# Four buffers instead of two in two edge stages of a graph network: scatter indices and finished rows in the source-ordered stage, gathered rows, near rows and indices in the first gate

## What was changed

In the first gate `ends`, `src_i` and the semaphores of their transfers become four, the loop is rewritten on `over_ring`, the near rows are loaded five blocks ahead instead of four, the gathers are issued five ahead instead of two, and the indices are written six ahead instead of five. `same`, `ends_t`, `gate`, `pay`, `out` stay two. In the source-ordered stage `put_i`, `out` and the scatter semaphores become four; its loop and its order stay.

```diff
 # first_gate
-        ends = [ph.sb(f"ends{s}", [P, G, P + 2]) for s in (0, 1)]
+        ends = [ph.sb(f"ends{s}", [P, G, P + 2]) for s in range(4)]
-        src_i = [ph.sb(f"src_i{s}", [P, G], I32) for s in (0, 1)]
+        src_i = [ph.sb(f"src_i{s}", [P, G], I32) for s in range(4)]
...
 # SyncE
-            def step(n, i, s, first, last):      # near(n+4), near_same(n+3), store(n), far_same(n+3)
+            def step(t):
+                load_near(t.ahead(5))
+                load_near_same(t.ahead(3))
+                store(t.ahead(-1))
+                load_far_same(t.ahead(2))
...
 # GpSimd
-                if not fresh(n):
-                    pool.wait_ge(turned, n - 1)
-                    pool.wait_ge(located, n - 1)
+                if not t.fresh(4):
+                    pool.wait_ge(turned, t.n - 3)
+                    pool.wait_ge(located, t.n - 3)
...
-            def step(n, i, s, first, last):
-                if there(n + 2, BLOCKS):
-                    rows_of(n + 2, s)
+            def step(t):
+                rows_of(t.ahead(5))
...
 # ScalarE
-                if not fresh(n):
-                    act.wait_ge(gathered[s], 64 * i)
+                if not t.fresh(4):
+                    act.wait_ge(gathered[t.s], 64 * t.i)
...
-                    copy(*ahead(n, i, s, 2))
-                    open_gate(*ahead(n, i, s, 2))
-                    locate(*ahead(n, i, s, 3))
-                    index(*ahead(n, i, s, 5))
+            def step(t):
+                index(t.ahead(6))
+                locate(t.ahead(2))
+                copy(t.ahead(2))
+                open_gate(t.ahead(2))
...
 # source_sums
-        out = [ph.sb(f"out{s}", [P, G, D]) for s in (0, 1)]
+        out = [ph.sb(f"out{s}", [P, G, D]) for s in range(4)]
+        put_i = [ph.sb(f"put_i{s}", [P, G], I32) for s in range(4)]
...
 # VectorE, place (finish alike)
-                s = t.slot(2)
+                s = t.s
                 dve.wait_ge(kept, t.n + 1)
-                if not t.fresh(2):
-                    dve.wait_ge(scattered[s], 64 * t.use(2))
+                if not t.fresh(4):
+                    dve.wait_ge(scattered[s], 64 * t.i)
```

More of the change, by code:

```diff
@@ L1874, in first_gate @@
         v, out = ([ph.sb(f"{n}{s}", [P, G, D]) for s in (0, 1)] for n in ("v", "out"))
-        src_i = [ph.sb(f"src_i{s}", [P, G], I32) for s in (0, 1)]
+        src_i = [ph.sb(f"src_i{s}", [P, G], I32) for s in range(4)]
         (indexed, located, turned, copied, spread, produced, gated, paid, summed, carried, mixed, finished, chain
          ) = ph.sems("indexed located turned copied spread produced gated paid summed carried mixed finished chain")
-        gathered, near_in, near_same, far_same, stored = ([ph.sem(f"{n}{s}") for s in (0, 1)] for n in (
-            "gathered", "near_in", "near_same", "far_same", "stored"))
+        gathered, near_in = ([ph.sem(f"{n}{s}") for s in range(4)] for n in ("gathered", "near_in"))
+        near_same, far_same, stored = ([ph.sem(f"{n}{s}") for s in (0, 1)] for n in ("near_same", "far_same", "stored"))
         block = ph.ctx.enter_context(nc.Block())
@@ L1888, in _, with load_near @@
         def _(sp):
-            def load_near(n, i, s):
-                if not fresh(n):
-                    sp.wait_ge(turned, n - 1)
-                    hold(sp, ph.passed)
-                run = st["x1_run"][bass.ds(back(n) * P, P)].rearrange("p (t w) -> p t w", t=G)
-                sp.dma_start(ends[s][:, :, 0:D], run[:, :, 0:D]).then_inc(near_in[s], 16)
-            def load_near_same(n, i, s):
-                if not fresh(n):
-                    sp.wait_ge(spread, n - 1)
+            def load_near(t):
+                if not t.inside(BLOCKS):
+                    return
+                if not t.fresh(4):
+                    sp.wait_ge(turned, t.n - 3)
+                    hold(sp, ph.passed)
+                run = st["x1_run"][bass.ds(back(t.n) * P, P)].rearrange("p (t w) -> p t w", t=G)
+                sp.dma_start(ends[t.s][:, :, 0:D], run[:, :, 0:D]).then_inc(near_in[t.s], 16)
@@ L1899, in load_near_same, with load_far_same @@
+            def load_near_same(t):
+                if not t.inside(BLOCKS):
+                    return
+                s = t.slot(2)
+                if not t.fresh(2):
+                    sp.wait_ge(spread, t.n - 1)
                     hold(sp, ph.passed)
-                sp.dma_start(same[s][0:D, :], st["same_next"][bass.ds(back(n), 1)].broadcast_to([D, BLOCK])
+                sp.dma_start(same[s][0:D, :], st["same_next"][bass.ds(back(t.n), 1)].broadcast_to([D, BLOCK])
                              ).then_inc(near_same[s], 16)
-            def load_far_same(n, i, s):
-                if not fresh(n):
-                    sp.wait_ge(summed, n - 1)
+            def load_far_same(t):
+                if not t.inside(BLOCKS):
+                    return
+                s = t.slot(2)
+                if not t.fresh(2):
+                    sp.wait_ge(summed, t.n - 1)
@@ L1906, in load_far_same @@
                     hold(sp, ph.passed)
-                sp.dma_start(same[s][D:P, :], st["same_next"][bass.ds(back(n), 1)].broadcast_to([D, BLOCK])
+                sp.dma_start(same[s][D:P, :], st["same_next"][bass.ds(back(t.n), 1)].broadcast_to([D, BLOCK])
                              ).then_inc(far_same[s], 16)
-            def step(n, i, s, first, last):
[L1911 to L1915, removed]
-                hold(sp, ph.passed)
-                sp.dma_start(run_rows(st["h1_tab"], back(n)), flat(out[s][:])).then_inc(stored[s], 16)
-                if there(n + 3, BLOCKS):
-                    load_far_same(*ahead(n, i, s, 3))
@@ L1921, in _, with store @@
[L1921 to L1926, removed]
+            def store(t):
+                if not t.inside(BLOCKS):
+                    return
+                s = t.slot(2)
+                sp.wait_ge(finished, t.n + 1)
+                hold(sp, ph.passed)
+                sp.dma_start(run_rows(st["h1_tab"], back(t.n)), flat(out[s][:])).then_inc(stored[s], 16)
@@ L1927, in _ @@
+            def step(t):
[3 more added lines that the diff above has]
+                load_far_same(t.ahead(2))
+            over_ring(sp, BLOCKS, step, 4, 5, 6)
+            store(At(BLOCKS - 1, (BLOCKS - 1) // 4, (BLOCKS - 1) % 4, 4))
             for s in (0, 1):
@@ L1931, in _, with rows_of @@
         def _(pool):
-            def rows_of(n, s):
-                pool.wait_ge(indexed, n + 1)
-                if not fresh(n):
-                    pool.wait_ge(turned, n - 1)
-                    pool.wait_ge(located, n - 1)
-                gather_rows(nc, [(ends[s][:, q, D:P + 2], q) for q in range(G)], st["x1_tab"], src_i[s], gathered[s],
-                            ph.passed)
-            def step(n, i, s, first, last):
-                if there(n + 2, BLOCKS):
-                    rows_of(n + 2, s)
-            rows_of(0, 0)
-            rows_of(1, 1)
-            over_pairs(pool, BLOCKS, step)
+            def rows_of(t):
+                if not t.inside(BLOCKS):
+                    return
+                pool.wait_ge(indexed, t.n + 1)
+                if not t.fresh(4):
+                    pool.wait_ge(turned, t.n - 3)
+                    pool.wait_ge(located, t.n - 3)
+                gather_rows(nc, [(ends[t.s][:, q, D:P + 2], q) for q in range(G)], st["x1_tab"], src_i[t.s],
+                            gathered[t.s], ph.passed)
+            def step(t):
+                rows_of(t.ahead(5))
+            over_ring(pool, BLOCKS, step, 4, 5, 6)
         @block.vector
@@ L1950, in _, with spread_near @@
             steps = Steps(dve, chain, 1)
[L1952 to L1960, removed]
+            def spread_near(t):
+                if not t.inside(BLOCKS):
+                    return
+                s = t.slot(2)
+                dve.wait_ge(turned, t.n + 1)
+                dve.wait_ge(near_same[s], 16 * (t.use(2) + 1))
+                if not t.fresh(1):
+                    dve.wait_ge(spread, t.n)
+                if not t.fresh(2):
+                    dve.wait_ge(mixed, t.n - 1)
+                before = 0.0 if t.fresh(1) else ends_t[1 - s][0:D, 0:1]
@@ L1961, in spread_near, with weigh @@
                 nc.vector.tensor_tensor_scan(ends_t[s][0:D, ::-1], same[s][0:D, ::-1], turn_b[s][0:D, ::-1], before,
                                              ALU.mult, ALU.add).then_inc(spread, 1)
[L1964 to L1967, removed]
+            def weigh(t):
+                if not t.inside(BLOCKS):
+                    return
+                s = t.slot(2)
+                dve.wait_ge(gated, t.n + 1)
+                if not t.fresh(2):
+                    dve.wait_ge(summed, t.n - 1)
@@ L1968, in weigh, with add_up @@
                 nc.vector.tensor_tensor(pay[s][D:P, :], gate[s][D:P, :], gate_b[s][D:P, :], ALU.mult
                                         ).then_inc(paid, 1)
[L1971 to L1977, removed]
+            def add_up(t):
```

(141 more changed lines are left out.)

15 lines of the change are left out of this document (3 added, 12 removed).

## What the kernel has to compute

```python
# layer 1, twice (the first gate is the first of the two)
msg = jax.nn.sigmoid(k[dst] + q[src]) * v[src]
agg = jax.ops.segment_sum(msg, dst, num_segments=num_nodes)
h = relu((agg + x @ Ws + b) @ Wl1 + bl1)
...
# layer 2 (the source-ordered stage closes it): softmax over the edges of a source
ex = jnp.exp(qk - seg_max[row])
alpha = ex / (seg_sum[row] + 1e-16)
aggr = jax.ops.segment_sum(alpha[:, :, None] * msg_j, row, num_segments=N).reshape(N, HID)
out = ssp(node_attr @ cen_w + cen_b + aggr) @ out_w + out_b      # ssp(x) = softplus(x) - log 2
x = layernorm(x + layernorm(out) * ln_g + ln_b)
```

## The kernel as it stood

| what | value |
|---|---|
| median of three runs | 8247.72 us |
| profiled execution, its own time | 8248.95 us |
| span of its trace | 8246.3 us |
| granted TensorE clock, mean | 0.699 |
| first gate, first to last gather issue | 2895.6 to 3520.8 us |
| source-ordered stage, first to last scatter issue | 5124.9 to 6460.3 us |
| GpSimd waits for `ga_src_i` of ScalarE | 120.7 us in 73 waits |
| VectorE waits at `ab_put_i` for the scatter's DMA | 329.5 us in 91 waits |
| VectorE, ScalarE, GpSimd busy in 5100 to 6461 us | 900.0, 814.4, 846.4 us |
| VectorE, ScalarE, GpSimd, TensorE busy in 2895 to 3525 us | 407.1, 152.7, 421.7, 385.3 us |

### Its profile

How to read it: one execution, slowest core, us unless ns; L and a number is a source line. 1 busy time by engine, 2 the same in 40 slices (tenths; PEclk the granted TensorE clock), 3 DMA queues, 4 the chain that set the end, 5 groups by cost and what they waited for, 6 DMA issues and landing times. The chain is left out here.

```text
span 8246.3 us, 107745 instructions
## 1 busy us (share of the span) xinstructions
PE 4162.5 (50%) x17071; PEld 2938.0 (36%) x17071; DVE 5414.0 (66%) x10345; ACT 3836.2 (47%) x9961; POOL 5164.6 (63%) x5069
## 2 busy tenths in 40 slices
PE   1000767771455556666665664555555577722222
PEld 1000555551333334434444443232232455522222
DVE  5112888887699856678878886666666666633333
ACT  0001666661699922256656665666665444411110
POOL 0674777775776166655557775666666555577777
PEclk9999887885677756655557776666666778755555
DMA  1122444441344344444445553111111355522222
GB/s 42 21 24 43 142 144 147 147 149 48 110 128 133 100 97 104 101 102 107 107 105 139 137 137 87 46 48 46 47 47 46 109 176 171 170 67 61 59 57 54
DMA packets 939840, 784.59 MB, mean 95 GB/s; under 512 B 537276, under 2 KB 684973, under 8 KB 939415
## 3 DMA queue, kind: packets, MB, share of 16 engines
q1 hardware_dynamic: 782968, 603.04, 24.8%
q0 software_dynamic: 156800, 180.84, 10.6%
HBM read 499.87 MB, written 294.03 MB: 96 GB/s over the span
## 5 line engine op out<-in xcount | busy, mean ns | idle before, releaser
L1007 POOL DMA_INDIRECT ab_two<-att_rows,ab_pair_i x392 | 464.6, 1185 | 405.3 <-issue 222.5
L1007 POOL DMA_INDIRECT sa_ends<-x_tab,sa_src_i x392 | 396.9, 1012 | 351.6 <-ACT sa_src_i L3521 254.5
L1007 POOL DMA_INDIRECT gb_ends<-h_tab,gb_src_i x392 | 414.7, 1058 | 318.5 <-ACT gb_src_i L999 212.1
L1007 POOL DMA_INDIRECT ga_ends<-x_tab,ga_src_i x392 | 421.7, 1076 | 224.8 <-ACT ga_src_i L2019 120.7
L1007 POOL DMA_INDIRECT ka_two<-pairs,ka_pair_i x392 | 370.0, 944 | 285.4 <-ACT ka_pair_i L748 171.6
L1618 POOL DMA_INDIRECT x_tab<-mb_run,mb_put_i x392 | 400.5, 1022 | 210.5 <-issue 95.3
L1007 POOL DMA_INDIRECT aa_ends<-x_tab,aa_src_i x392 | 394.0, 1005 | 168.2 <-issue 100.2
L3003 POOL DMA_INDIRECT x_tab<-ab_out,ab_put_i x392 | 406.4, 1037 | 140.1 <-issue 139.8
L1007 POOL DMA_INDIRECT ma_ends<-in_x,ma_dst_i x392 | 411.9, 1051 | 119.5 <-issue 111.0
L3867 PE MATMUL bank<-ident,sb_pay 128*65 128x128 f32 x392 | 109.5, 435 | 740.5 <-DVE sb_pay L3754 740.5
L1007 POOL DMA_INDIRECT ma_ends<-in_x,ma_src_i x392 | 392.3, 1001 | 134.8 <-issue 127.2
(11 more groups left out here) (608 smaller groups left out, 16638.4 us busy)
## 6 DMA issues: line engine op xcount, KB each, us to landing
att_rows<-aa_term SPq DMA_DIRECT2D x98, 268.0 KB
x_tab<-ma_wide SPq DMA_DIRECT2D x98, 264.0 KB
ma_xn<-in_x SPq DMA_DIRECT2D x98, 256.0 KB
h_tab<-ma_h_out SPq DMA_DIRECT2D x98, 256.0 KB
x_tab<-ma_z_out SPq DMA_DIRECT2D x98, 256.0 KB
mb_l_x<-x_tab SPq DMA_DIRECT2D x98, 256.0 KB, 2.9
mb_l_res<-x_tab SPq DMA_DIRECT2D x98, 256.0 KB
x_tab<-mb_l_out SPq DMA_DIRECT2D x98, 256.0 KB, 2.1
```

The source lines that it names most:

```text
L1007: nc.gpsimd.indirect_dma_start(dst, None, table, bass.IndirectOffsetOnAxis(ap=index[:, q:q + 1], axis=0)).then_inc(sem, 16)
```

## Measured

New time over old: 0.9696, so faster.

The kernel takes 7996.36 us (median of four runs, 7993.77 to 8003.3) against 8247.06 us before (median of four): 251 us less, a ratio of 0.9696 with a 95% interval of 0.9679 to 0.9713. The forecast was 8055 us, in a range of 7990 to 8130.

What follows compares the result with a forecast made beforehand. The prediction took both stages to be bound by rings of waits through GpSimd, each closed by two buffers. It summed 8247.7 - 80 (first gate) - 115 (source-ordered stage) to about 8053 us, predicting 8055, range 7990 to 8130 us.

Steps and rivals of the forecast that it cites:

- First gate: 80 us forecast: First gate: four buffers put indices and free rows two blocks ahead, saving 80 us of 107 us idle.
- GpSimd's busy time and its gaps, 540 us: First gate: the floor the stage falls toward, 421.7 us busy plus 118 us of issue gaps, 5.5 us a block.
- 107 us of idle time: First gate: GpSimd's idle 224.8 us without about 118 us of issue gaps, said to be mostly the wait for indices.
- The ring that was to come next: First gate: scan, TensorE, sigmoid, weigh, scan, put at 4.98 us, so fitting below 5.5 us a block.
- that the gain is smaller than the wait: Source-ordered stage: VectorE's 3.55 us wait per block goes, but the period of 13.94 us falls only 1.25 us.
- a second ring: Source-ordered stage: gather landing, ScalarE's step, `keep` 5.1 us later, next gather; stays closed as gathered pairs keep two buffers.
- the length of that ring: Source-ordered stage: period near 12.7 us after losing 1.09 and 0.16 us; over some 92 steady blocks, 115 us.
- The slower way: First gate: shared DMA engines lengthen 1076 ns issues by a third, costing 140 us; kernel about 8280 us; slower, chance 0.02.

## Looking back

### Why the prediction was right in its direction and too small

The kernel took 7996.36 us where 8055 was forecast, and 251 us less than before where 195 was. The main cause is shown: in the source-ordered stage VectorE stopped some 3.6 us in nearly every block (329.5 us in 91 waits) for a scatter to land before it might overwrite one of two small index tiles. With four buffers for those indices alone the kernel took 0.9763 of its time before, 195 us less, and the stage took 1140.0 us, as long as with the full change (1335.4 before, 1140.7 after); with four buffers for the finished rows alone nothing moved (ratio 1.0005).

- **First gate: 80 us forecast, 83.0 us measured, in part by luck.** The forecast said that GpSimd's busy time and its gaps, 540 us, would be left, and the stage takes 542.2 us. The forecast took 80 us of 107 us of idle time without a reason for the other 27. Of those 107 us, 20.4 are one wait ahead of the stage's first gather, which the kernel after has too (20.3 us), so only 87 could be gained. It also put that idle time down mostly to the wait for indices. That was not enough: with four buffers for the indices alone the stage took 619.9 us, with four for the gathered rows alone 617.4 us, against 625.2 before. Both had to be opened together, and the change did so. The ring that was to come next, from scan to scan over TensorE and ScalarE, was put at 4.98 us a block; the stage now takes 5.5, so that ring did not show.
- **Source-ordered stage, that the gain is smaller than the wait: right.** The forecast said that the 3.55 us of each block would not all be won, because a second ring stays closed: gather, landing, ScalarE's step up to `keep` (its copy out of the gathered pairs), next gather. The wait was 329.5 us, the gain 194.7. Moving `keep` back by some 1.9 us in each step made the period of a block 13.89 us instead of 11.86 and cost 178 us. With this ring opened, by four buffers for the gather indices, ScalarE's wait for the landing was gone and the stage lost 21.1 us more. So it does hold the stage after the change, and a ring of ScalarE and VectorE is only 0.2 us a block shorter.
- **Source-ordered stage, the length of that ring: the step that missed.** The forecast took 12.7 us a block and 115 us in all by keeping every other term of the ring at its old length, and letting only 1.09 us of ScalarE's wait for VectorE's `y` and 0.16 us of its wait for the scatter indices vanish. The ring measures 11.86 us. The term that was mis-sized is the gather issue inside it, as these lines of the kernel before show, the page first and then the first and fourth gather of a block:

```profile
L1007 POOL DMA_INDIRECT ab_two<-att_rows,ab_pair_i x392 | 464.6, 1185 | 405.3 <-issue 222.5
...
L3003 POOL DMA_INDIRECT x_tab<-ab_out,ab_put_i x392 | 406.4, 1037 | 140.1 <-issue 139.8
...
5810.92 1.25 POOL L1007 DMA_INDIRECT ab_two<-att_rows,ab_pair_i  x1 [3.09 <-ACT ab_res L3193]
...
5815.49 0.94 POOL L1007 DMA_INDIRECT ab_two<-att_rows,ab_pair_i  x1 [0.30 <-issue]
```

From the first gather's start to the fourth's end it was 5.51 us before (5810.92 to 5816.43) and is 4.94 us after (5615.48 to 5620.42). ScalarE's run from the gather indices to `keep`, without its waits, went from 3.84 to 3.63 us; the landing (1.96 and 1.93 us) and the hand-over to GpSimd (0.96 and 0.95 us) stayed. Over the stage the gathers' busy time fell from 464.6 to 398.0 us, 66.6 us less (1185 to 1015 ns each), which covers most of the 79.7 us by which the forecast of 115 was short. The issue was taken as a constant, and in the traces it depends on what VectorE runs beside it.
- **Where the gathers' time went.** About two thirds of it moved: the scatters' busy time rose by 45.7 us, but they lie outside the ring. Before, a block's first gather was issued inside VectorE's 1.28 us scan, at 5598.58 us for one, and took 1.91 us. After, a scatter is issued inside that scan (5611.58 us) and takes 1.60 us, while the first gather takes 0.99 us. The shift comes with the wait: with four buffers for the scatter indices alone the gathers took 398.5 us and the scatters 450.5, with four for the finished rows alone, where the wait stayed, 463.3 and 408.0. No run moved the issues and nothing else; that VectorE's neighbour sets their length is read from the traces.
- **What was not forecast and went the other way.** The stage behind the source-ordered one, whose code is the same, took 738.1 us before and 756.6 after. It took 738.2 and 731.1 us in the two kernels with only the source-ordered stage changed, and 754.9 to 760.3 us in the four other kernels that had the new loop in the first gate. So its 18 us come with the rewritten first gate. The trace shows them as a longer wait of GpSimd for ScalarE's indices (254.5 to 271.5 us); why stays open, and no run tried it. The stage before the source-ordered one took another 4.7 us, but in other runs it varied from 736.6 to 750.8 us.
- **The sum.** 83.0 + 194.7 - 18.5 - 4.7 = 254.5 us, the 254.2 us by which the spans differ. Against the forecast 195 us, the source-ordered stage gave 80 us more, the first gate 3 us more and the untouched stages 23 us less. The last of these hid a part of the first, and brought the total nearer to the forecast than its largest term was.
- **The slower way: it didn't come.** The forecast's strongest way to a slower kernel was that gathers that run five blocks ahead share the DMA engines with other transfers, and each issue gets longer. The mean in the first gate went only from 1076 to 1082 ns. With the rows alone in four buffers it was 1153 ns, so longer issues are possible there; whether the DMA engines have a part in it no run tells.

### What to carry to other kernels

When a wait is taken away, walk the next ring round, and price each of its pieces at the place in time where it will then fall: here the issue of an indirect transfer was not a constant, and the mean gather went from 1185 to 1015 ns. A wait shows the resource that came last, not the only one; in the first gate doubling the buffers of the indices or those of the rows gave 5 and 8 us of a stage of 625, and doubling both gave 83. And ask which of several doubled buffers is waited for: in the source-ordered stage tiles of 128 x 4 indices gave everything, and the rows of 128 x 256 nothing.

### What the runs showed of the hardware

GpSimd's issue of an indirect transfer mostly took 0.95 to 1.02 us (the medians of the two changed stages), and up to 1.9 us beside some instructions of VectorE. The first gate of the kernel after shows which, on its timeline:

```profile
3200.78 1.27 DVE L1970 TENSOR_TENSOR_SCAN ga_ends_t<-ga_same,ga_ends_t,bank 64x512 f32<-64x512 f32 x1 [0.39 <-PE bank L2105]
3201.40 0.95 POOL L1007 DMA_INDIRECT ga_ends<-x_tab,ga_src_i  x1 [0.30 <-issue]
...
3202.08 1.28 DVE L1993 TENSOR_TENSOR_SCAN ga_ends_t<-ga_same,ga_carry,ga_pay 64x512 f32<-64x512 f32 x1
...
3202.66 1.47 POOL L1007 DMA_INDIRECT ga_ends<-x_tab,ga_src_i  x1 [0.30 <-issue]
...
3207.19 0.96 POOL L1007 DMA_INDIRECT ga_ends<-x_tab,ga_src_i  x1 [0.30 <-issue]
3207.25 1.28 DVE L1993 TENSOR_TENSOR_SCAN ga_ends_t<-ga_same,ga_carry,ga_pay 64x512 f32<-64x512 f32 x1
```

The scan L1970 reads one operand from SBUF and the other from PSUM (`bank`); the issue that began inside it took 0.95 us. The scan L1993 reads both from SBUF; the issue that began inside it ended at 3204.13, 0.77 us after the scan's end at 3203.36. The last pair shows the other order: there the issue began 0.06 us ahead of the scan, and took 0.96 us; the scan took 1.28 us, no longer than elsewhere. The kernel before shows the same in the source-ordered stage, with the first gather of a block, and with the third beside a TENSOR_TENSOR of two SBUF operands:

```profile
5598.41 1.28 DVE L3077 TENSOR_TENSOR_SCAN ab_run<-ab_fade,ab_run,ab_rise 128x512 f32<-128x512 f32 x1
5598.58 1.91 POOL L1007 DMA_INDIRECT ab_two<-att_rows,ab_pair_i  x1 [3.07 <-issue]
...
5602.01 0.68 DVE L3084 TENSOR_TENSOR ab_both<-ab_run,ab_recip 64x512 f32<-64x512 f32 x1
5602.07 1.45 POOL L1007 DMA_INDIRECT ab_two<-att_rows,ab_pair_i  x1 [0.30 <-issue]
```

The first ended at 5600.49, 0.80 us after its scan of two SBUF operands at 5599.69, the third at 5603.52, 0.83 us after its TENSOR_TENSOR at 5602.69. It is so over a long stretch: the 85 gathers of the kernel before that began inside this scan between 5200 and 6400 us took 1.25 to 1.93 us, by how early in the scan they began, and all ended 0.79 to 0.82 us after it. After the change it is a scatter that falls there, and it ends at 5613.18, 0.80 us after its scan at 5612.38. So in these rows an issue that starts inside such an instruction does the larger part of its work only when that is over.

The other way round a wait shows too, in the kernel after:

```profile
5212.88 1.27 POOL L3012 DMA_INDIRECT x_tab<-ab_out,ab_put_i  x1 [0.30 <-issue]
...
5213.75 0.40 DVE L2417 TENSOR_SCALAR ab_n_mean<-ab_n_sum 128x4 f32<-128x4 f32 x1
```

This TENSOR_SCALAR takes 0.17 us in most blocks. Here it began 0.87 us into an issue, took 0.40 us and ended with it, at 5214.15.

The Trainium skill, page "SBUF — State Buffer", section "Who interferes with whom", states that a VectorE instruction with two SBUF inputs contends with a GpSimd instruction that reads SBUF. It states too that one with at most one SBUF input, outside the modes that use both port pairs, does not contend with GpSimd. The rows above agree with both, with 1.47 and 1.91 us inside scans of two SBUF operands and 0.95 us inside the scan with a PSUM operand. The same section calls the shared port pair an exclusive lock, and says for the two-port modes that whoever issues first has it for the whole instruction while the other blocks. The TENSOR_SCALAR that ended with the issue fits this. For a scan that starts second the rows do not show it: the scan took 1.28 us behind an issue that had begun 0.06 us earlier, the same as alone. That the port is the cause of the longer issues was not tried by a run of its own.
